# A graph layer and a mixture of experts on one core: six row buffers in the scan, the attention's hops spread over more quads, its end behind the edge steps

**Profiler page.** The page is one execution under the profiler, slowest core; times in us unless marked ns, Lnnn a source line. Parts: engine busy times, 40 slices in busy tenths (PEclk is TensorE's granted clock), DMA queues, the critical chain, the costliest instruction groups (busy, mean ns, idle before and its releaser), DMA issues. The chain is left out here.

```text
span 1441.3 us, 16734 instructions
## 1 busy us (share of the span) xinstructions
PE 1237.2 (86%) x5351; PEld 851.0 (59%) x5351; DVE 926.3 (64%) x2347; ACT 638.4 (44%) x1032; POOL 678.3 (47%) x533
## 2 busy tenths in 40 slices
PE   5857689998999984677771799999999999999998
PEld 0213158777777751111111588888878887888886
DVE  6554757677667734466765677766666767766652
ACT  2343356565565532466661343344334433344431
POOL 5647827767667632233333345444444444444321
PEclk9987989999999996899995799999999999999999
DMA  9985907878777857999975123222223323222111
GB/s 325 334 269 161 325 20 140 147 144 141 136 138 148 133 62 225 318 340 339 325 250 185 59 88 107 99 88 88 88 88 116 117 88 112 92 87 81 48 57 45
DMA packets 118940, 221.71 MB, mean 154 GB/s; under 512 B 14432, under 2 KB 19580, under 8 KB 118862
## 3 DMA queue, kind: packets, MB, share of 16 engines
q1 hardware_dynamic: 100942, 178.69, 37.6%
q0 software_dynamic: 17920, 42.12, 16.8%
HBM read 137.05 MB, written 83.72 MB: 153 GB/s over the span
## 5 line engine op out<-in xcount | busy, mean ns | idle before, releaser
L1566 POOL TENSOR_TENSOR hid_low<-work,hid_high 128x512 fp32r<-128x512 f32 (+1 forms) x80 | 107.3, 1341 | 234.0 <-ACT hid_high L1605 234.0
L421 POOL DMA_INDIRECT gsum<-arena,scatter_at x80 | 130.1, 1627 | 102.7 <-DMA gsum<-arena,scatter_at 54.0
L1837 PE MATMUL bank<-y_high,w_in_high 128*128 128x512 f32 (+1 forms) x400 | 163.0, 407 | 1.4 <-DVE y_low L1700 1.4
L1874 PE MATMUL bank<-w_out_high,hid_high 128*128 128x512 f32 (+1 forms) x395 | 159.7, 404 | 0.7 <-issue 0.7
L1837 PE MATMUL bank<-y_low,w_in_high 128*128 128x512 f32 (+1 forms) x400 | 157.2, 393 | 0.0
L1837 PE MATMUL bank<-y_high,w_in_low 128*128 128x512 f32 (+1 forms) x400 | 157.2, 393 | 0.0
L1874 PE MATMUL bank<-w_out_high,hid_low 128*128 128x512 f32 (+1 forms) x395 | 156.3, 396 | 0.0
L1874 PE MATMUL bank<-w_out_low,hid_high 128*128 128x512 f32 (+1 forms) x395 | 156.0, 395 | 0.0
L810 PE MATMUL bank<-node_x,node_affine 128*1 128x512 f32 (+1 forms) x158 | 86.5, 699 | 55.1 <-POOL node_affine L370 55.1
L951 PE MATMUL bank<-w_low,sum_high 128*128 128x512 f32 x320 | 126.2, 394 | 0.0
L951 PE MATMUL bank<-w_high,sum_low 128*128 128x512 f32 x320 | 126.2, 394 | 0.0
(11 more groups left out here) (259 smaller groups left out, 2770.7 us busy)
## 6 DMA issues: line engine op xcount, KB each, us to landing
gsum<-zeros SPq DMA_DIRECT2D x20, 1032.0 KB, 11.2
sum_in<-gsum SPq DMA_DIRECT2D x19, 1032.0 KB, 7.7
node_x<-in_x SPq DMA_DIRECT2D x19, 1024.0 KB, 7.3
x_in<-in_x SPq DMA_DIRECT2D x19, 1024.0 KB, 10.0
zbuf<-z_rows SPq DMA_DIRECT2D x19, 1024.0 KB, 5.1
z_in<-zbuf SPq DMA_DIRECT2D x19, 1024.0 KB, 5.2
rows<-in_x SPq DMA_DIRECT2D x19, 1024.0 KB, 5.2
out<-rows SPq DMA_DIRECT2D x19, 1024.0 KB, 4.3
```

What stands on the lines that cost most here:

```text
L421: nc.gpsimd.indirect_dma_start(gsum[:, :], bass.IndirectOffsetOnAxis(ap=scatter_at[:, j % 4, b:b + 1], axis=0), rows_out[:, j % 4, b, :], ...
L1566: nc.gpsimd.tensor_tensor(hid_low[:, s, c, 0:width], product[:, c % 2, 0:width], hid_high[:, s, c, 0:width], ALU.subtract).then_inc(hid_lo ...
L1837: last = nc.tensor.matmul(psum[:, 0:width], w[:, k, c * P:(c + 1) * P], m[:, s, k, 0:width], start=(k == 0 and m is y_high and w is w_in_h ...
L1874: last = nc.tensor.matmul(out_bank[tile % 2][0:n, :], m[:, s, k, at], w[:, k, :], start=(k == order[0] and m is hid_high and w is w_out_high),
```

**Starting point.**

| | us |
|---|---|
| median of 3 runs | 1443.43 (1439.74 to 1443.74) |
| the profiled execution | 1443.39 |
| its span | 1441.3 |
| PE busy | 1237.2 (86%) |
| VectorE (DVE) busy | 926.3 (64%) |
| ScalarE (ACT) busy | 638.4 (44%) |
| POOL busy | 678.3 (47%) |
| transfers | 221.71 MB, mean 154 GB/s |

**Task.**

```python
h = layernorm(x)                                   # all of the graph layer works on h
xn = batchnorm(h, norm1_g, norm1_b)                # needs sums and square sums over all 10000 rows
agg = segment_sum(xn[src], dst) / max(deg, 1)      # 10000 edges, dst sorted
conv_out = relu(agg @ W_conv + b_conv)
# attention over the first 64 rows only (the dense batch holds 64 rows), 8 heads of 64, 256 features:
q, k, v = h64 @ Wq, h64 @ Wk, h64 @ Wv
phi(t) = exp(t @ proj.T - 0.5 |t|^2 - peak) / 16 + 1e-6    # peak: per row for q, per head for k
attn = (phi(q) @ (phi(k).T @ v)) / (phi(q) @ sum(phi(k))) @ Wo
x = x + batchnorm(conv_out + attn[batch, pos] + h, norm2_g, norm2_b)
x = x + experts(layernorm(x))                      # 8 experts, 2 chosen per row, one shared
```

**Modification.** SP: six slots for quads 0 to 14, three for the rest, which use slots 0 to 2 again while `edge_x` now lies in slots 3 to 5 (`ring`). Loads run six quads ahead, so nine quads of rows are issued before the loop's later zero writes, and gathers start at J = 13 instead of 12, after quads up to 11 are done with. `wo` is loaded during the edge steps into the first slots. The squares get two more slots, and from J = 13 a second tile goes to PE. `node_shift(J - 1)` now stands behind the statistics of quad J.

Attention: queries and keys are projected with the weights as the stationary operand, so that they come out transposed for two heads at a time; the norms come from a product with `of_head`; the keys come before the queries; the peak over rows is a transpose on PE, a reduction on VectorE and a product with a diagonal, at J = 9, 10 and 11. Features, products and transposes follow at J = 13 to 18. The last products, the normalisation, and `wo` come after the bias product behind the edge steps.

Between scan and edges: `h2_sum` is added into the square bank by one product, eight transposes and one product replace the 16 products, the first two steps are summed by destination before `convolve(0)`, which waits for `w_low` chunk by chunk. Statistics of steps 2 and 3, `edge_pow(1)` and `edge_shifts(1)` come later.

The diff, cut to its core:

```diff
-    node_x = sb("node_x", [P, 3, QT, D])
+    ring = sb("ring", [P, 6 * QT * D])
+    node_x = ring[:].rearrange("p (s k d) -> p s k d", s=6, k=QT)
...
+    LONG = 15
+    EARLIER = [J - 6 if J < LONG else J - 3 for J in range(QUADS)]
+    slot = [J % 6 if J < LONG else EARLIER[J] % 6 % 3 for J in range(QUADS)]
...
+    FIRST_GATHER = 13
+    def square_slot(J, k):
+        return k if k > 0 else (5 if J % 2 else J % 4 * 2)
...
+        if J == QUADS - 1:
+            return list(range(len(quad(J))))
+        return ([0] if J % 2 == 0 else []) + ([1] if J >= FIRST_GATHER else [])
...
         def load_quad(J):
-            s = J % 3
-            if J > 2:
-                sp.wait_ge(x_summed, J - 2)
-                sp.wait_ge(h_squared, tiles_until(J - 2))
+            s = slot[J]
+            if EARLIER[J] >= 0:
+                sp.wait_ge(x_summed, EARLIER[J] + 1)
+                sp.wait_ge(h_squared, tiles_until(EARLIER[J] + 1))
...
         load_quad(1)
+        load_quad(2)
         load_weight(wq, "Wq", qkv_loaded)
...
         load_weight(wk, "Wk", qkv_loaded)
+        load_quad(3)
         load_weight(wv, "Wv", qkv_loaded)
...
+        load_quad(4)
+        load_quad(5)
...
         for J in range(QUADS):
             zero(4 * J, 4)
-            if J + 3 < QUADS:
+            if 6 <= J + 6 < LONG:
+                load_quad(J + 6)
+            elif LONG <= J + 3 < QUADS:
                 load_quad(J + 3)
-            if J == 1:
-                load_weight(wo, "Wo", wo_loaded)
...
             load_dst(j)
+            if j == 8:
+                sp.wait_ge(x_summed, QUADS)
+                sp.wait_ge(h_squared, tiles_until(QUADS))
+                load_weight(wo, "Wo", wo_loaded)
...
-            if J == 12:
-                pool.wait_ge(idx_ready, 1)
-            if 12 <= J < 12 + RING:
-                gather(J - 12)
+            if J == FIRST_GATHER:
+                pool.wait_ge(idx_ready, 2)
+                pool.wait_ge(x_summed, 12)
+                pool.wait_ge(h_squared, tiles_until(12))
+            if FIRST_GATHER <= J < FIRST_GATHER + RING:
+                gather(J - FIRST_GATHER)
             if J == 17:
...
         pool.wait_ge(few_var_ready, 2)
         nc.gpsimd.tensor_tensor(var1[:], var1[:], neg_half[:], ALU.pow).then_inc(few_rstd_ready, 1)
...
...
         for J in range(QUADS):
             square(J)
...
+            if J == 10:
+                exponentials(1, K_HEADS, 0, 1)
+            if J == 12:
+                exponentials(0, Q_HEADS[0], 4, 2)
+            if J == 14:
+                exponentials(0, Q_HEADS[1], 0, 3)
+            if J == QUADS - 2:
+                edge_h_and_high(0)
+        edge_h_and_high(1)
         act.wait_ge(x_summed, QUADS)
-        act.wait_ge(pe_squares, pe_squares_until(QUADS))
+        act.wait_ge(pe_squares, pe_squares_until(QUADS) + 1)
...
-        act.wait_ge(attention_over, 1)
-        edge_h_and_high(0)
-        edge_h_and_high(1)
+        sums_high(0)
         act.wait_ge(bn1_ready, 1)
...
-        sums_high(0)
         for j in range(STEPS):
...
+        def q_and_k():
+            dve.wait_ge(qkv_ready, 3)
+            o.then(nc.vector.tensor_scalar(qkT[:].rearrange("p k c n -> p (k c n)"), bank[2][:], SCALE, None, ALU.mult))
+            nc.vector.tensor_copy(v_ones[:, :, 0:DH], bank[3][0:SEQ, :].rearrange("p (h d) -> p h d", h=H))
+            nc.vector.tensor_tensor(qk_square[:], qkT[:], qkT[:], ALU.mult).then_inc(qk_ready, 1)
...
+        def k_peaks_of_heads():
+            dve.wait_ge(k_peak_done, 1)
+            o.then(nc.vector.tensor_reduce(k_peak_of_head[:], bank[4][0:H, 0:SEQ], AX_X, ALU.max))
+            nc.vector.tensor_scalar(k_peak_diag[:], ident[0:H, 0:H], k_peak_of_head[:], None, ALU.mult
+                                    ).then_inc(k_peaks, 1)
...
             node_statistics(J)
+            if J > 0:
+                node_shift(J - 1)
...
-                nc.vector.tensor_copy(qkT[0][:].rearrange("p h n -> p (h n)"), bank[4][0:DH, :]).then_inc(qT_ready, 1)
...
             if J == 8:
-                peaks(0)
...
-            if J == 9:
-                features(0)
...
             if J == 10:
...
+                k_peaks_of_heads()
             if J == 11:
-                exponent_bias(1)
+                k_exponent_bias()
+            if J == 13:
+                q_exponent_bias(0)
+                features(1, 1)
+            if J == 14:
+                q_exponent_bias(1)
+            if J == 15:
...
+                edge_statistics(1)
+            if J == 17:
+                same_destination(0)
+            if J == 18:
+                edge_shifts(0)
                 dve.wait_ge(featT_done, 1)
...
-            node_shift(J)
...
+                same_destination(1)
+        node_shift(QUADS - 1)
         dve.wait_ge(affine_ready, QUADS)
...
-        edge_shifts(1)
-        same_destination(1)
-        scatter_index(1)
         edge_low(0)
+        scatter_index(0)
+        edge_low(1)
...
+        sums_low(0)
         dve.wait_ge(few_rstd_ready, 2)
         dve.wait_ge(params_loaded, 48)
         nc.vector.tensor_tensor(bn1[:, 0, :], var1[:], g1[:], ALU.mult).then_inc(bn1_ready, 1)
...
-        sums_low(0)
+        edge_statistics(2)
+        edge_statistics(3)
+        scatter_index(1)
         for j in range(STEPS):
+            if j == 0:
+                edge_shifts(1)
...
+        normalised_attention()
...
+        attention_without_last()
+        dve.wait_ge(attn_done, 3)
+        nc.vector.tensor_copy(attn_rows[:], bank[1][0:SEQ, :])
...
-        def project(k, w):
+        def project_transposed(k, w):
+            for m in range(DC):
+                for c in range(DC):
+                    last = nc.tensor.matmul(bank[2][:, (k * DC + m) * SEQ:(k * DC + m + 1) * SEQ],
+                                            w[:, c, m * P:(m + 1) * P], h64T[:, c, :],
+                                            start=(c == 0), stop=(c == DC - 1))
+            last.then_inc(qkv_ready, 1)
...
+        def norms():
+            for k in range(2):
+                for c in range(DC):
+                    nc.tensor.matmul(bank[4][0:SEQ, k * H + 2 * c:k * H + 2 * c + 2], qk_square[:, k, c, :], of_head[:],
+                                     start=True, stop=True)
...
             if J == 6:
-                for k in range(2):
...
+                pe.wait_ge(qk_ready, 1)
+                norms()
+                scores(1, K_HEADS, 0)
...
+        pe.wait_ge(pool_squares, pool_squares_until(QUADS) + 1)
+        nc.tensor.matmul(square_bank[0:1, :], ones[:, 0:1], h2_sum[:], start=False, stop=False, skip_group_check=True
+                         ).then_inc(pe_squares, 1)
         add_squares(QUADS - 1)
...
             s = j % 2
+            if j == 0:
+                pe.wait_ge(featT_ready, 1)
             pe.wait_ge(sum_low_ready, 2 * j + 2)
...
                 for k in range(DC):
+                    if j == 0 and b == 0:
+                        pe.wait_ge(w_low_ready, k + 1)
                     for m, w in ((sum_high, w_high), (sum_high, w_low), (sum_low, w_high)):
...
-        pe.wait_ge(attention_over, 1)
+        pe.wait_ge(shift_summed, 1)
+        pe.wait_ge(sum_rows_ready, 1)
+        for k in range(2):
+            for c in range(DC):
...
+        nc.tensor.matmul(bank[5][:, 2 * DC:2 * DC + 1], ones[:], shift_sum[:], start=True, stop=True
+                         ).then_inc(sums_ready, 1)
         sum_by_destination(0)
-        pe.wait_ge(w_low_ready, DC)
-        for j in range(STEPS):
+        sum_by_destination(1)
+        convolve(0)
+        for j in range(1, STEPS):
             if j + 1 < STEPS:
                 sum_by_destination(j + 1)
             convolve(j)
...
+        pe.wait_ge(sum_low_ready, 2 * STEPS)
...
+        last.then_inc(attn_done, 1)
+        pe.wait_ge(attn_ready, 2)
+        pe.wait_ge(wo_loaded, 16)
```

More of the change, by code:

```diff
@@ L254, in quad, with square_before @@
         return [P] * QT if J < QUADS - 1 else [P] * (z.FULL - QT * J) + [z.REST]
+    LONG = 15
+    EARLIER = [J - 6 if J < LONG else J - 3 for J in range(QUADS)]
+    slot = [J % 6 if J < LONG else EARLIER[J] % 6 % 3 for J in range(QUADS)]
+    turn = [sum(slot[i] == slot[J] for i in range(J + 1)) for J in range(QUADS)]
+    FIRST_GATHER = 13
+    def square_slot(J, k):
+        return k if k > 0 else (5 if J % 2 else J % 4 * 2)
+    def square_before(J, k):
+        past = [(i, q) for i in range(J) for q in range(len(quad(i))) if square_slot(i, q) == square_slot(J, k)]
+        return past[-1] if past else None
     def squares_on_pe(J):
```

341 lines of the change are left out of this document (151 added, 190 removed).

**Effect.** The kernel now needs 2.9% less time.

The changed kernel takes **1402.53 us** (median of 4 runs, 1401.13 to 1405.04) against 1443.59 before (4 runs, 1439.74 to 1449.56): ratio 0.9714, 95% interval 0.9678 to 0.975. Forecast were 1411, 1403 to 1420 for its own case, 1398 to 1427 over all. The profiled execution took 1401.13 us for a span of 1399.4.

The account below looks back on a forecast made before the run. Bounds: the scan by transfers and a hole around POOL's reduction with three row buffers, the edge steps by chained scatters. Scan -33.6, handover -1.5, Wo +1, attention's end +1.5 take 1443.4 to 1411 us; range 1398 to 1427.

Parts of the forecast that it names:

- the floor of the transfers: Scan: moving 46.2 MB, then the last statistics, lets the last variance be ready no earlier than 143 us.
- The term on top of that floor: Scan: 5 us added to the higher floor because buffers couple the transfers and POOL.
- The last variance: End of the scan: the last quad's variance ready at 148 us instead of 181.57, a gain of 33.6 us.
- The forecast's 140 for POOL: Scan: POOL's work of 122.6 us plus waits at quad 7 and for squares on PE makes 140.
- only the hole closes: Rival, 12%: the scan gains only the 13.75 us around POOL's partition reduction, kernel at 1431 us.
- Quad 6: Scan: VectorE's step waits for the third projection, so POOL reaches quad 7 at about 63 instead of 51.
- Projections: Scan on PE: query and key projections as 16 matmuls of 64 columns take 4.3 us instead of 3.65.
- The second square on PE: Scan from quad 13: ScalarE waits for PE's slot, about 1 us a quad for seven quads.
- From variance to first pair: Between scan and edge steps: first scatter 31 to 32 us after the last variance instead of 33.7, 1.5 us gained.
- Wo: Edge steps: its 1 MB load among the scatters costs 1 us, bounds 0 and 3.
- The attention's end: Behind the last edge step on PE: about 12 us of work, mostly covered, costs 1.5 us, bounds 0 and 8.
- Everything fits: Rival, 12%: last variance at 142 us and 5 us from the tail, kernel at 1400 us.

Follow-up runs that it names:

- e1: Kernel before without GpSimd's partition reduction, a row's own peak used instead of the peak over rows: 1425.8 us, ratio 0.9878.
- e3: Changed kernel with the maximum over rows back on GpSimd as a partition reduction at quad 10, six row buffers kept: 1418.0 us, ratio 0.9827.
- e5: Kernel before without its partition reduction and without its attention behind the projections and the copy of values, zeros as its rows: 1413.0 us, ratio 0.9786.
- e2: Changed kernel with three row buffers instead of six: 1411.5 us, ratio 0.9772.
- e7: Changed kernel with three row buffers and each quad's shift back at the end of its own quad on VectorE: 1410.4 us, ratio 0.9758.
- e11: e9 with each quad's shift back in its own quad on VectorE, six buffers kept: 1390.4 us, ratio 0.969.
- e6: Changed kernel with the second square of each quad from quad 13 on back on GpSimd instead of TensorE: 1406.8 us, ratio 0.9745.
- e4: Changed kernel with Wo loaded earlier, between scan and scatters: 1396.4 us, ratio 0.9674.
- e12: Changed kernel without the end of its attention, zeros written as the attention's rows: 1384.6 us, one run.
- e8: Changed kernel with the statistics of edge steps 2 and 3 in VectorE's gaps of the tail: 1398.6 us, ratio 0.9668.
- e9: Changed kernel with Wo loaded early, edge statistics 2 and 3 in VectorE's gaps, and GpSimd's third edge power behind the second scatter pair: 1388.0 us, ratio 0.9677.
- e10: e9 with ScalarE's copies of the row sums ahead of the first two edge steps: 1393.2 us, ratio 0.9706.

**Why the prediction was right, and what it missed.**

The whole range held, and so did the floor of the transfers. The term on top of that floor did not, and took the forecast's own case (1403 to 1420) with it: 6.4 of the 8.5 us between 1411 and 1402.5 are the variance.

- **The last variance: the step that failed in size.** Forecast 148, measured 141.57; over the six profiles of this scan 138.5 to 142.0. The transfer floor of 143 was nearly the answer. By the trace 347, 320, 337 and 350 GB/s flowed from 0 to 36, to 72, to 112 and to 136 us, which is 45.9 of the 46.2 MB; with the 5.5 us that the forecast put behind the transfers this makes 142. The 5 us "for coupling" on top of the higher floor had no row behind them and didn't show. I had also taken POOL's end for the variance's: POOL took up the last variance at 144.02, 2.5 us after it was ready, being busy until then with squares of the quad before and two gathers. The forecast's 140 for POOL was 4 us short, without harm to the variance.
- **What the 40 us consist of.** The reduction alone 10.8 (e1), or 12.6 with six buffers (e3), against the 13.75 that I gave it; the rival "only the hole closes" was wrong in its size too. The hops up to 12.0 (e5), squares and the rest of the scan at least 6.2, the buffers 11.0 (e2), or 8.0 where the shift isn't late (e7, e11). I had named buffers and reduction; the spreading of the hops had no term of its own, and may be as large as either. The 27.8 us in 14 waits of POOL for VectorE are no price for it: 22.7 us in 10 waits are left without any attention.
- **Quad 6.** POOL's power of quad 7 was forecast at 63 and began at 62.24, after 7.90 us of waiting.
- **Projections.** Forecast 4.3, measured 3.79 each, at a granted clock of 0.97 in the stretch. The Trainium skill's rule (TensorE: Matmul & The Clock Gate, LDWEIGHTS) made 3.4 of it, from 107 ns a load. In the trace a single load lasts 186 to 193 ns, but the loads overlap, and one pair of load and product takes 118 ns, nearer to the rule.
- **The second square on PE.** I took it for a cost of 1 us a quad. ScalarE's waits for it were 0.2 to 1.1 us, and in e6's profile the edit as a whole gains 4.4 us.
- **From variance to first pair.** 31 to 32 forecast, 32.5 measured; the sums began on PE 13.3 us after the variance (at 154.84), 12 forecast. Against the variance the second pair didn't gain 1 us but lost 1.7. Its interval from the first grew by 2.9 us, as long as POOL's wait of 2.94 us for the variance of its third edge power, ahead of that pair; before it had waited 0.18 us there.
- **Wo.** Forecast +1, bounds 0 to 3: 2.7 by e4. It went out 0.4 us behind a pair. "A step has idle transfer time" holds on average and not at that moment.
- **The attention's end.** Forecast +1.5, measured none (e12: 12.1 us from the last pair on, 12.2 with it). The product with Wo took 5.43 us and not 3.65, at a granted clock of 0.69 from 503 to 509 us, and VectorE was done at 509.2, 2.7 us ahead of the next stage.
- **The rivals.** "Everything fits" (1400) came nearest for the scan (142 for 141.6) and in total (1400 for 1402.5), not for the tail: it had 5 us from there and 1 lost on Wo, and 1.2 and 2.2 were measured. No hop stalled the scan; the longest wait at one was 12.4 us, at quad 6, where it was expected, and the next 5.1.

**What to carry to other kernels.**

Give each floor of a stage its own time and its own engine, and add for coupling only what a row shows: here the change added slots, and 5 us of coupling didn't come. Before pricing many small waits between two engines, ask what ends them; of the 27.8 us in fourteen here, 22.7 stayed when the work that seemed to cause them was taken out. A later place for a producer's last step can cost a buffer of every ring that it holds. And a transfer moved "into idle time" of a chain of dependent transfers costs what it costs the one beside it: put it ahead of the chain.

**What the runs showed of the hardware.**

Round the last quad PE's granted clock differs from run to run of the same code. Between 140 and 150 us it was 0.93 in the changed kernel and 0.66 in e4, most of it at the lower of the two levels (1.2 GHz), after PE had stood idle for 3.1 us instead of 1.4. The same six matmuls of the last quad took, in the changed kernel,

```profile
144.97 2.82 PE L852 MATMUL bank<-ring,node_affine 128*1 128x512 f32 x6 [1.39 <-POOL node_affine L404]
```

and in e4

```profile
142.06 4.76 PE L851 MATMUL bank<-ring,node_affine 128*1 128x512 f32 x6 [3.10 <-POOL node_affine L403]
```

ScalarE waits for PE's squares behind them, and the first pair came 35.2 us after the variance instead of 32.5. The same split runs through the other profiles: 4.3 to 4.5 us for these six matmuls after 3.1 us of idling in e8, e9, e10 and e11, and 2.82 us after 1.4 in e12. It doesn't follow the variance, which was early in e12 (138.5) and late in e8 (142.0). In the changed kernel and e12 the eight matmuls of the quad before had run in part at the lower level (5.29 us where the others took 3.59), which is also why PE idled less. What decides between the two is open.

A partition reduction used once costs POOL a second pause at least as long as the first: 7.5 to 7.7 us until the next ordinary operation, in both kernels that have it. The Trainium skill (GPSIMD Engine Reference, Instruction dispatch) gives about 6 us to a first call of freshly loaded code; 5.8 and 7.7 us were measured ahead of the reduction in the two kernels.
